# Gate-scaled weights computed inside the first attention, and MLP results added and measured by halves

## What was changed

The magnitudes and scales of the six main weights of layer 0 are computed with the last adaptive weight's, in place of after the adaptive chain. The gate rows of layers 2 and 3 are computed after the scan, and their bias is added by GpSimd. GpSimd scales the first weight after the scan layer's norms, and the five others in the first attention, one behind each unit's maxima. Each MLP product of a batch goes to two banks, two tiles each, and VectorE adds and measures by these halves; the last store goes by halves. Transposes wait for each tile. Four of the twelve stacking transfers of batch 0 are issued from ScalarE, and the turn of batch 1 comes after the first maximum.

```diff
-                for part in range(3):
-                    stack(0, part)
+                stack(0, 0)
+                sp.wait_ge(sem(f"a{a}_mid"), 1)
+                for j in [j for j, piece in enumerate(PIECES) if piece == 1]:
+                    sp.dma_start(QZ[j::SLOT, 0, :, :], spl[:, 0, 1, 0, :]).then_inc(sem(f"a{a}_stack0"), 16)
                 stack(1, 0)
...
-            for b in range(B):
-                sp.wait_ge(sem("x_done"), b + 1)
-                sp.dma_start(out[b].rearrange("(t p) d -> p t d", p=128), x_tok[:, bt(b)]).then_inc(sem("stored"), 16)
-            sp.wait_ge(sem("stored"), 16 * B)
+            for k in range(2 * B):
+                b, t0 = k // 2, 2 * (k % 2)
+                sp.wait_ge(sem("x_done"), k + 1)
+                sp.dma_start(out[b].rearrange("(t p) d -> p t d", p=128)[:, t0:t0 + 2],
+                             x_tok[:, 2 * k:2 * k + 2]).then_inc(sem("stored"), 16)
+            sp.wait_ge(sem("stored"), 16 * 2 * B)
...
-            pool.wait_ge(sem("ld_w123"), 16 * 5)
-            pool.wait_ge(sem("gates"), 3)
...
+            mask_bias = row0[:, 0:B * TB * D].rearrange("p (t d) -> p t d", d=D)
+
+            def whole_gates(l):
+                pool.wait_ge(sem("gates"), l + 1)
+                g = gbc[:, l].rearrange("p b k d -> p b (k d)")
+                link(nc.gpsimd.tensor_tensor(g, g, wide(rowg[:, 2 * D * l:2 * D * (l + 1)], B), ALU.add))
+
+            def gated_weights(n):
+
+                w, at = WG0[n]
+                k, layer, which = (1, 4, 2, 2, 1, 4)[n], n // 2, n % 2
                 if n == 2:
                     link(nc.gpsimd.tensor_tensor(rowg[:, 8 * D:9 * D], rowg[:, 8 * D:9 * D], rowg[:, 12 * D:13 * D], ALU.add))
                 src = w[:, at:at + k * D].rearrange("p (c d) -> p c d", c=k)
...
+            def masked_biases(b):
+                for t in tiles(b):
+                    link(nc.gpsimd.tensor_scalar(mask_bias[:, t], gate_bias(2, b), maskf[:, t:t + 1], None, ALU.mult))
+
+            APART = {0: lambda: (whole_gates(1), whole_gates(2)), 1: lambda: gated_weights(1), 2: lambda: gated_weights(2),
+                     3: lambda: (gated_weights(3), masked_biases(0)), 4: lambda: (gated_weights(4), masked_biases(1)),
+                     5: lambda: gated_weights(5)}
+
             for b in range(B):
...
                     root(stage, b)
+            pool.wait_ge(sem("ld_w123"), 16 * 5)
+            whole_gates(0)
+            gated_weights(0)
             for t in range(B * TB):
                 pool.wait_ge(sem("hu"), t + 1)
...
+                            if item == "parts" and n == 0 and u in APART:
+                                APART[u]()
                             if item == "max" and i[0] == n_max - 1:
...
             def wide_scales():
-                weight_scales(4, 4, 5)
-                dve.sem_inc(sem("wscales"), 1)
-
-            def main_scales():
-                weight_scales(5, 5, 11)
+                weight_scales(4, 4, 11)
                 dve.sem_inc(sem("wscales"), 1)
...
-            main_scales()
             modulation(2)
...
-                        dve.wait_ge(sem("n_y"), B * MLP_NO[n] + b + 1)
                         dve.wait_ge(sem("n_bias"), B * n + b + 1)
-                        if n == 2:
-                            for i, t in enumerate(tiles(b)):
-                                last = v.scalar_tensor_tensor(x_tok[:, t], bank[6 + b][:, i * D:(i + 1) * D],
-                                                              maskf[:, t:t + 1], x_tok[:, t], ALU.mult, ALU.add)
-                            link(last)
-                        else:
-                            link(v.tensor_tensor(x_tok[:, bt(b)], x_tok[:, bt(b)], bank3(6 + b), ALU.add))
-                        if n == 5:
-                            dve.sem_inc(sem("x_done"), 1)
-                        else:
-                            norm(n + 1, b)
+                        for part in range(2):
+                            at = TB * b + 2 * part
+                            dve.wait_ge(sem("n_y"), 2 * (B * MLP_NO[n] + b) + part + 1)
+                            y = bank[6 + part][:, 0:2 * D].rearrange("p (t d) -> p t d", d=D)
+                            if n == 2:
+                                for i in range(2):
+                                    last = v.scalar_tensor_tensor(x_tok[:, at + i], y[:, i], maskf[:, at + i:at + i + 1],
+                                                                  x_tok[:, at + i], ALU.mult, ALU.add)
+                            else:
+                                last = v.tensor_tensor(x_tok[:, at:at + 2], x_tok[:, at:at + 2], y, ALU.add)
+                            last.then_inc(sem("y_read"), 1)
+                            dve.wait_ge(sem("y_read"), 2 * (B * MLP_NO[n] + b) + part + 1)
+                            if n == 5:
+                                dve.sem_inc(sem("x_done"), 1)
+                            else:
+                                for t in range(at, at + 2):
+                                    last = v.bn_stats(st6[:, t], x_tok[:, t])
+                                link(last)
+                        if n != 5:
+                            norm_rest(b, NORMS[n + 1][2], "n_var")
+                            n_normed(n + 1, b)
...
             squares(3, ADA)
-            wide_magnitudes(1).then_inc(sem("absum"), 1)
+            wide_magnitudes(1)
+            act.wait_ge(sem("ld_w0"), 16)
+            for j in range(6):
+                last = magnitudes(5 + j, w0_f[:, W0_AT[j]:], NWA + W0_AT[j], W0_N[j])
+            last.then_inc(sem("absum"), 1)
             squares(4, D)
...
             ternaries(3, 4)
-            act.wait_ge(sem("ld_w0"), 16)
-            for j in range(6):
-                last = magnitudes(5 + j, w0_f[:, W0_AT[j]:], NWA + W0_AT[j], W0_N[j])
-            last.then_inc(sem("absum"), 1)
-            gates(0)
-            act.wait_ge(sem("wscales"), 2)
             for i in range(4, len(PARTS)):
                 rounded(i)
...
                 for t in tiles(b):
-                    last = s_.activation(dst[:, t], src[:, t], ACT.Identity, bias=magic[:, 0:1], scale=q4[:, 3, m, t:t + 1])
-                last.then_inc(sem(done), 1)
+                    s_.activation(dst[:, t], src[:, t], ACT.Identity, bias=magic[:, 0:1],
+                                  scale=q4[:, 3, m, t:t + 1]).then_inc(sem(done), 1)
...
                 if b == 0:
-                    gates(1)
-                    gates(2)
+                    gates(0)
                     mx_squares(1)
                 a_ints(b, 2)
...
                 s_.copy(pbc[:, b, 2 * D:], bank[4 * b + 2]).then_inc(sem("pbc_copied"), 1)
+            gates(1)
+            gates(2)
             quantise(1, "fac_o", 2, vq[1], 0, vq[1], "qm_o")
...
+                    def lower_pieces():
+
+                        if a == 0:
+                            act.wait_ge(sem("zeroed"), 16)
+                        act.wait_ge(sem(f"a{a}_mid"), 2)
+                        for j in [j for j, piece in enumerate(PIECES_K) if piece == 1]:
+                            s_.dma_start(KZ[j::SLOT, 0, :, :], spl[:, 1, 1, 0, :]).then_inc(sem(f"a{a}_stack0"), 16)
+                        for qk, (dst, pieces) in enumerate(((QZ, PIECES), (KZ, PIECES_K))):
+                            act.wait_ge(sem(f"a{a}_split"), qk + 1)
+                            j = pieces.index(2)
+                            s_.dma_start(dst[j::SLOT, 0, :, :], spl[:, qk, 2, 0, :]).then_inc(sem(f"a{a}_stack0"), 16)
+
                     for b in range(B):
+                        if b == 1 and a == 0:
+                            lower_pieces()
                         modulate(n, b, bank[TURN_BANK], "n_T", TURNS.index((n, b)) + 1)
+                        if b == 1 and a == 1:
+                            lower_pieces()
                         for qk in range(2):
                             i = 2 * b + qk
...
                 for b in range(B):
-                    t_.matmul(out_[:, 2 * b * D:2 * (b + 1) * D], ones[0:1, :], rowg[0:1, 2 * D * l:2 * D * (l + 1)],
-                              start=True, stop=False)
                     for k, part in enumerate((2, 5)):
                         last = t_.matmul(out_[:, (2 * b + k) * D:(2 * b + k + 1) * D], cbc[:, b],
-                                         w[:, part * D:(part + 1) * D], start=False, stop=(k == 1))
+                                         w[:, part * D:(part + 1) * D], start=True, stop=True)
...
-            gate_rows(0, w1)
...
-            gate_rows(1, w2)
-            pe.wait_ge(sem("wscales"), 2)
-            gate_rows(2, w3)
...
+            gate_rows(0, w1)
+
+            def turn(bk, src, b, done=None, made=None, at=None):
                 for i, t in enumerate(tiles(b)):
+                    if made:
+                        pe.wait_ge(sem(made), TB * (b if at is None else at) + i + 1)
```

(87 more changed lines are left out.)

5 lines of the change are left out of this document (2 added, 3 removed).

## The program it belongs to

```python
# layer 0: gated linear scan, then an MLP, all with quantised products
scale = 1.0 / clip(mean(abs(w)), 1e-05); wq = clip(round(w * scale), -1, 1) / scale
i = silu(bitlinear(mx, wi)) * (1 - f);  f = sigmoid(bitlinear(mx, wf));  g = bitlinear(mx, wg)
o = rmsnorm(hgrn_scan(i, f), gn) * silu(g)
x = x + g_msa * bitlinear(o, wo);  x = x + g_mlp * hgrn_mlp(layernorm(x) * (1 + sc_mlp) + s_mlp)
# layer 1 and layer 3: attention (16 heads of 8; causal in layer 3) and an MLP of 512 hidden features
x = x + gate_msa * (softmax(q @ k.T * scale) @ v @ w_proj + b_proj)
x = x + gate_mlp * (gelu(h2 @ w_fc1 + b_fc1) @ w_fc2 + b_fc2)
# layer 2: two MLPs of 256 hidden features, the first one masked
x = x + gate_msa * where(m, fwd(norm) + bwd(norm), 0);  x = x + gate_mlp * (gelu(ff_norm @ ff_w1) @ ff_w2)
# shift, scale and gate rows: silu(c) @ w_ada + b_ada in each layer
```

## Where the time went without the edit

| What | us (the last row: a share) |
|---|---|
| time before, median of 3 (465.52 to 466.42) | 465.76 |
| profiled execution, its own time | 466.24 |
| its span | 464.4 |
| TensorE busy | 322.8 |
| VectorE busy | 292.2 |
| ScalarE busy | 258.0 |
| GpSimd busy | 118.8 |
| GpSimd busy between 69 and 88 us, where it scales the weights | 17.98 |
| TensorE's mean granted clock over the span, as a share of full | 0.907 |

### Profiler output for the unedited kernel

How to read it: one execution, slowest core, us unless ns; L and a number is a source line. 1 busy time by engine, 2 the same in 40 slices (tenths; PEclk the granted TensorE clock), 3 DMA queues, 4 the chain that set the end, 5 groups by cost and what they waited for, 6 DMA issues and landing times.

```text
span 464.4 us, 6129 instructions
## 1 busy us (share of the span) xinstructions
PE 322.8 (70%) x2108; PEld 152.3 (33%) x2108; DVE 292.2 (63%) x678; ACT 258.0 (56%) x564; POOL 118.8 (26%) x178
## 2 busy tenths in 40 slices
PE   0239964452245736599989998877777889998786
PEld 0127543321114512122222234644422233333264
DVE  2677587657667668998888633255577566663130
ACT  2667777364465411578888885343405555666542
POOL 0011019940363542010000010323301232322410
PEclk9999999999965767599999999999865899998799
DMA  7950170000000052200000000000432000000001
GB/s 253 416 218 1 47 320 3 1 0 1 1 0 0 0 137 68 68 2 1 3 2 1 3 2 1 1 1 0 112 93 68 2 1 4 2 2 1 2 0 47
DMA packets 11941, 21.89 MB, mean 47 GB/s; under 512 B 2043, under 2 KB 10623, under 8 KB 11263
## 3 DMA queue, kind: packets, MB, share of 16 engines
q1 hardware_dynamic: 11908, 21.49, 13.5%
HBM read 14.54 MB, written 0.52 MB: 32 GB/s over the span
## 4 chain that ended last, share of the span: by engine, by line
PE 43%; DVE 23%; ACT 15%; POOL 8%; issue 7%; SPq 2%; DMA 1%; DVEq 0%; ACTq 0%; POOLq 0%
PE pe L1595 9%; ACT big L1253 7%; DVE nm L967 7%; PE pe L1617 7%; PE pe L1649 5%; PE pe L1570 4%; PE pe L1495 3%; PE pe L1573 3%; POOL rstd L358 3%; PE pe L1545 2%; DVE xn L529 2%; PE pe L1460 2%; DVE st L519 2%; PE pe L1360 1%; SPq L328 1%
## 5 line engine op out<-in xcount | busy, mean ns | idle before, releaser
L967 DVE TENSOR_REDUCE nm<-pe 128x2 f32<-128x1024 f32 (+2 forms) x112 | 124.3, 1145 | 41.6 <-PE pe L1573 30.2
L1253 ACT ACTIVATE big<-pe 128x512 f32<-128x512 f32 (+3 forms) x256 | 116.3, 522 | 51.0 <-PE pe L1617 48.5
L1595 PE MATMUL pe<-big,scr 128*32 128x256 f32 (+3 forms) x704 | 65.8, 451 | 3.2 <-ACT scr L1226 2.9
L1570 PE MATMUL pe<-big 62*128 62x512 bf16 (+3 forms) x256 | 51.8, 380 | 18.4 <-DVE nm L967 17.0
L1617 PE MATMUL pe<-big 64*128 64x512 bf16 (+3 forms) x256 | 58.0, 365 | 8.1 <-DVE scr L858 4.8
L358 POOL TENSOR_TENSOR rstd<-var,half 128x4 f32<-128x4 f32 x26 | 28.0, 1078 | 115.1 <-DVE var L524 76.0
L1617 PEld LDWEIGHTS pe<-big 64*128 64x128 bf16 x256 | 16.4, 94 | 65.7 <-ACT big L1253 36.0
L441 POOL CAST nm<-nm 128x16 bf16<-128x16 f32 x16 | 3.1, 196 | 122.0 <-DVE nm L967 122.0
L451 POOL TENSOR_SCALAR_AFFINE_SELECT big<-big 128x512 f32<-128x512 f32 x32 | 20.1, 635 | 31.4 <-ACT big L1253 30.9
L529 DVE TENSOR_SCALAR xn<-x_tok,mv,rstd 128x128 f32<-128x128 f32 x64 | 18.5, 353 | 14.1 <-POOL rstd L358 13.9
L1205 ACT ACTIVATE hT<-pe,modc 128x512 f32<-128x512 f32 x12 | 9.3, 778 | 32.2 <-PE pe L1360 32.2
(11 more groups left out here) (196 smaller groups left out, 577.7 us busy)
## 6 DMA issues: line engine op xcount, KB each, us to landing
big<-tern SPq DMA_DIRECT2D x48, 128.0 KB, 2.4
big<-in_fill SPq DMA_DIRECT2D x1, 4096.0 KB, 12.7
big<-in_wa SPq DMA_DIRECT2D x1, 2304.0 KB, 12.4
w<-in_w SPq DMA_DIRECT2D x2, 1152.0 KB, 18.5
big<-in_w SPq DMA_DIRECT2D x1, 1024.0 KB, 14.2
w<-in_w SPq DMA_DIRECT2D x1, 896.0 KB, 20.3
rowg<-in_rowg SPq DMA_DIRECT2D x1, 832.0 KB, 18.2
big<-in_wa SPq DMA_DIRECT2D x1, 704.0 KB, 6.1
```

The source lines that it names most:

```text
L967: v.tensor_reduce(dst, src[:, :, 0:w * len(pairs)].rearrange("p r (h w) -> p r h w", w=w), AX.X, ALU.max, negate=True).then_inc(sem(f"a{a} ...
L1253: s_.activation(P[:, kt % PRING, 2 * p + j, q0:S], bank[SINGLES[i % 3]][:, q0:S], ACT.Exp, scale=SCALE).then_inc(sem(f"a{a}_p"), 1)
L1570: last = t_.matmul(dsts[par][:, k * wd:(k + 1) * wd], QZ[rows, b, 2 * g + i, qt * 128:(qt + 1) * 128], KZ[rows, b, 2 * g + i, 0:wd], start ...
L1595: last = t_.matmul(bank[PV_BANK][32 * h:32 * h + 32, lo:hi], V[b][:, kt, HG * g + h, :], P[:, k % PRING, h, lo:hi], start=(kt == 0), stop= ...
```

## Measured

New time over old: 0.967, so faster.

The kernel takes 450.62 us, median of 4 runs (449.63 to 452.28), against 466.09 us before (median of 4, 465.52 to 466.81): a ratio of 0.967, 95% interval 0.963 to 0.971. It is 15.5 us faster. The profiled execution took 449.63 us, its span is 447.9 us.

A forecast was written before the change was run, and what follows sets the result against it. The prediction took the kernel as a chain of short steps on four engines and summed each link's gain to 18.5 us; new limits take about 1 us back, giving 448.3 us, between 443.0 and 455.0.

The forecast's parts named there:

- The scales: Layer 0's main weights: scales taken earlier let ScalarE round some 8 us sooner, squares limited by VectorE's rows; 6.5 us off.
- GpSimd, forecast 4.5 us: Scan's gated product waits for GpSimd scaling gate weights; moving the scaling into the first attention takes 4.5 us off.
- The rival: First attention: some 18 us of GpSimd scaling holds up VectorE and the maxima, ending at 467.5 us; slower given 0.03.
- Tile-wise transposes ahead of the attention: Transposes that follow tile by tile, priced after the GpSimd scaling move, give 1 us more.
- The MLPs: Halves overlap matmuls, about 0.8 us at each of three hand-overs, tile-wise transposes 0.4 us each: 3.5 us off.
- The attention starts: Four stacking transfers move to ScalarE's queue, since issuing from one queue is slow: 1 to 1.5 us each, 2.5 together.
- The end: The last store of the kernel gives 0.5 us.

## Looking back

### Why the prediction was right, and which of its terms were mis-sized

The forecast was 448.3 us, between 443.0 and 455.0, by a sum of 18.5 us less 1 us; the kernel takes 450.62 us in place of 466.09. **The main cause of the gain is that two waits in the first 91 us are gone: layer 0's weights were rounded late because their scales came late (5.5 us), and the scan's gated product queued behind GpSimd's weight scaling (6.3 us with the steps ahead of it).** Together these are 11.8 of the 16.5 us by which the profiled span fell.

The closeness of the total is in part luck. The terms of the sum came to 15.2 us in the two traces in place of 18.5: two were larger than forecast, by 1.8 and 0.2 us, and four smaller, by 0.5 to 1.9 us. Two passages that the sum did not price gave another 1.3 us, 3.2 us gained in one and 2.0 us lost in the other (point 8).

1. **The scales, forecast 6.5 us.** ScalarE waited 4.69 us for them before its roundings. With them early the first squares of layer 0 start at 50.35 us in place of 55.86: 5.5 us. With the scales alone put late again the wait is 4.40 us, the squares start at 54.92 us, and the kernel takes 454.1 us, 3.5 us more. The mechanism is as forecast, and the squares now wait 2.29 us for VectorE's rows. What was mis-sized is how much sooner these rows come: forecast 3 us, measured 2.1 us (50.24 in place of 52.36). A part of that is the single trace: in the five other kernels with early scales the squares start at 49.56 to 49.93 us, and the changed kernel's trace is already 0.3 to 0.4 us behind theirs at 25.66 us, ahead of the moved magnitudes. The gate product taken out of TensorE's way is worth 0.9 us of this: with late scales and the product moved the squares start at 54.92 in place of 55.86 us.

2. **GpSimd, forecast 4.5 us.** From the squares to the gated product it takes 28.48 us in place of 34.81: 6.3 us. The forecast took 4.11 us between the end of TensorE's transposes and the product, and 0.4 us for stretched steps ahead of it. The 4.11 us are gone as forecast (0.06 us are left). The under-sized part is what comes ahead: the transposes end 28.42 us after the squares in place of 30.70, 2.3 us. With products of the same sizes put where the scaling stood, and nothing else changed, the product comes 35.08 us after the squares, and the kernel takes 458.9 us, 8.3 us more. There 6.06 us are queueing and 0.6 us slower steps ahead. So the queue on GpSimd is shown. With half of these products, so that nothing queued behind them, the passage is 1.4 us longer, all of it ahead of the product, and the kernel takes 450.4 us. How the 2.3 us divide between VectorE's steps stretched beside GpSimd, shorter gate copies on ScalarE and transposes that follow tile by tile stays open, as no run took the latter two back. The Trainium skill, "GPSIMD Engine Reference", section 1 (Specifications), says that GpSimd shares its SBUF interface with VectorE and that VectorE's instructions with two SBUF inputs contend for it. The trace agrees: a product of two SBUF tiles went from 0.68 to 1.77 us beside GpSimd, and the maximum of one tile stayed at 0.69 us.

3. **The rival, that GpSimd's scaling inside the first attention would hold it up and end the kernel at 467.5 us.** It does not: from the third burst of exponentials to the first MLP's product both kernels take 87.2 us. The first of the five weights and two gate rows are handled ahead of that burst, in the passage that became 1.6 us longer; but two other kernels with the same GpSimd work there take 41.51 and 41.65 us for it, as the kernel before (41.61).

4. **Tile-wise transposes ahead of the attention, forecast 1 us.** From the gated product to the first query product 0.55 us were gained. That is not clear of the spread: seven kernels with the same code there take 67.75 to 69.32 us for it, and the kernel before took 68.98. The shorter step in point 2 belongs to the same change of transposes.

5. **The MLPs, forecast 3.5 us: this step failed in size.** From the first MLP's product to the second attention's modulated rows 1.56 us were gained. With whole batches again it is 0.72 us longer: the halves give 0.7 us, not the 2.4 us forecast (0.8 us at each of three hand-overs). Two things were overlooked. The first half's addition is now released by GpSimd's bias (1.42 and 1.39 us of waiting). And for batch 1 the product is long complete when VectorE comes to it, so that halves only add starts: from its first addition to the root 3.00 us in the masked MLP (301.71 to 304.71), in place of 2.72 (313.76 to 316.48).

6. **The attention starts, forecast 2.5 us: this step failed.** From the first query product to the first maxima's scores 0.36 us were gained in the first attention, and from the modulated rows to the scores 0.2 us in the second. Neither is clear of the spread: with all stacking transfers from one queue again the two passages take 11.39 and 12.15 us, and in the six kernels with two queues 11.07 to 11.67 and 11.77 to 12.22 us. The forecast took issue for the only limit. With one queue the last transfer lands 2.43 us after its issue; with two it is issued 2.4 us sooner and lands after 4.66 us. The Trainium skill, "DMA: Bandwidth & Descriptors", section "Queues, rings and completion order", says that SyncE's and ScalarE's queues each have a ring on the same 16 DMA engines, which take turns between them; the two landings agree with that.

7. **The end, forecast 0.5 us**, gave 0.7 us.

8. **Not in the forecast: two passages that go with TensorE's clock.** The head of the first attention, from query product to third burst, is 1.6 us longer (2.0 us without the 0.36 us of its start), and the second attention 3.2 us shorter. Over the eight kernels profiled the head takes 43.2 to 44.0 us where its first part has a clock of 0.64 to 0.68, and 41.5 to 42.6 us at 0.70 to 0.71, whichever place the second batch's turn has. The second attention takes 98.3 to 98.8 us in four of them, at a granted clock of 0.88 over the passage; 100.6 us in one, at 0.86; and 101.8 to 101.9 us in three, at 0.83. Two of these three have the changed code for it. No run here set the clock, so this stays a correlation. It may be a part of why the times that the experiments give back (8.3, 3.5 and 2.7 us) do not equal what they give back at their own points of the timeline (6.6, 4.6 and 1.5 us).

### What to carry to other kernels

In a chain of short steps, look for the engine that does work nobody needs yet ahead of work that somebody waits for, and move the former to a stage where that engine has pauses. Price such a queue from the moment when the released step's other inputs are there, not from the idle time in the row alone (4.11 us against 2.99 here), and look at the steps ahead of it as well. Splitting a hand-over in halves paid here only where the consumer stood waiting for the product; count what else releases it, and what each half adds. Compare marks along the timeline, not totals, when TensorE's clock changes level on its own, and take the spread of a passage over kernels that share its code before a few tenths are called a gain.

### What the runs showed of the hardware

The clock in a window can be checked against the durations of equal matmuls. In the changed kernel, L1367's matmuls, all of one shape, ahead of and behind the first record of the clock at 91.5 us (the window with its clock, then the group with its mean ns):

```profile
85.00:91.40 6.40, 6.40 (x17) 1.00 0.00 0
L1367 PE MATMUL pe<-w,cbc 128*128 128x128 f32 x12 | 2.9, 434 | 0.0
```

```profile
91.80:92.60 0.80, 0.70 (x7) 1.00 0.00 0
L1367 PE MATMUL pe<-w,cbc 128*128 128x128 f32 x3 | 0.5, 275 | 0.0
```

In the kernel before, bf16 matmuls of one shape ahead of its first record at 128.9 us, in a stretch recorded at half level, and in one recorded at full:

```profile
104.00:111.00 7.00, 2.55 (x14) 1.00 0.01 2
L1368 PE MATMUL pe<-tern,qT 128*128 128x128 bf16 x8 | 1.2, 307 | 1.8 <-ACT qT L1129 1.8
```

```profile
144.00:149.30 5.30, 4.21 (x24) 0.50 0.00 0
L1432 PE MATMUL pe<-tern,hqT 128*128 128x128 bf16 x12 | 1.9, 314 | 0.0
```

```profile
149.60:150.50 0.90, 0.40 (x4) 1.00 0.00 0
L1432 PE MATMUL pe<-tern,hqT 128*128 128x128 bf16 x4 | 0.4, 222 | 0.8 <-DVE hqT L821 0.8
```

At full level a bf16 matmul of this shape takes 222 ns and at half level (1.2 GHz) 314 ns; at 104 to 111 us it takes 307 ns, though the window says 1.00. So TensorE was at half level there, and the 1.00 only says that no record had come yet. If all the time ahead of the first record counts as half, the mean over the span is 0.77 before and 0.78 after, an estimate, in place of 0.907 and 0.886. The clocks of the two attentions lie behind the first record in every kernel.

In the second attention TensorE is busy 87.50 us before and 84.86 us after with the same 692 matmuls, and 86.38 us in the kernel with all transfers from one queue. The passage before, and then with one queue:

```profile
338.54:440.33 101.79, 87.50 (x692) 0.83 0.06 16
```

```profile
326.35:426.96 100.61, 86.38 (x692) 0.86 0.06 17
```

In the tail of the second attention the same instructions took 7.40 us before, from the last copy but one to the last, 5.22 us after, and 6.60 us in the kernel with half the extra GpSimd work. TensorE in these three stretches, each in its own kernel:

```profile
432.93:440.33 7.40, 6.55 (x44) 0.55 0.01 3
```

```profile
419.34:424.56 5.22, 4.11 (x44) 1.00 0.02 5
```

```profile
418.31:424.91 6.60, 5.54 (x44) 0.74 0.01 4
```

These few microseconds go with the clock and are larger than several of the effects that the change was made of. The Trainium skill, "TensorE: Matmul & The Clock Gate", Part 1, says that the gate has two levels and keeps its own time, which a kernel's start does not reset; that would let equal code meet a change of level at different places, as seen here.
